# PSUM operands for VectorE in gather passes, and GpSimd adding the step sums of two capsule passes

## What was changed

Capsule passes 2 and 3: the message buffers go from two to four; ScalarE copies each step's sum out of one of four PSUM banks into SBUF, and GpSimd, not VectorE, adds it to the block, three steps behind its message. The queue that loads z returns a slot after the step's message, not after its sum. In all gather passes the index row of the one-hot and the per-node factors lie in PSUM, and window results that lay in SBUF between two VectorE operations stay in PSUM. The PSUM banks are shared out anew; in the mean pass two products now take turns in one bank.

```diff
-        msg = sb("msg", [P, 2, TILES * P])
+        msg = sb("msg", [P, 3, TILES * P])
-        ps_c = [psum(f"ps_c{i}", [P, TILES * P]) for i in range(2)]
-        ps_t = [bank[:, :].bitcast(bf16)[:, 0:TILES * P] for bank in ps_c]
+        ps_c = psum("ps_c", [P, TILES * P])
+        beside = psum("beside", [P, 512])
+        ps_t = [bank[:, :].bitcast(bf16)[:, 0:TILES * P] for bank in (ps_a, ps_b)]
+        iota_p = beside[:, 0:P]
+        dinv_p = beside[:, P:P + NB]
+        rdeg_p = beside[:, P + NB:P + 2 * NB]
+        one_p = beside[:, 2 * P:2 * P + 1]
+        share_p = [beside[:, 3 * P + i * TILES * CAPS:3 * P + (i + 1) * TILES * CAPS] for i in range(2)]
+        caps_p = ps_c[:, 0:GROUP * CAPS]
+        edge_h = ps_c[:, :].rearrange("p (t f) -> p t f", f=P)
...
+        messages_at = [msg[:, i, :] for i in range(3)] + [before[:, :, :].rearrange("p g n -> p (g n)")]
+        sums_out = [m[:, 0:P] for m in (next_row, next_block)] + [iota[:, 0:P], iota[:, P:2 * P]]
+        four_sums = (ps_sum[0], ps_sum[1], ps_a, ps_b)
+        caps_sums = {CAPS1: ps_sum, CAPS2: four_sums, CAPS3: four_sums}
...
-                    sp.wait_ge(step_summed, in_range(key) + (1 + STEPS * p))
+                    sp.wait_ge(msg_ready if p in (CAPS1, CAPS2, CAPS3) else step_summed,
+                               in_range(key) + (1 + STEPS * p))
                     sp.sem_inc(slot_free, 1)
...
                 def body(s, k, chunk, have):
+                    if have(0):
+                        make(s, k, chunk)
+                    if have(3):
+                        add(s.back(3), k - 3, chunk(3))
+
+                def add(s, k, chunk):
...
+                    pool.wait_ge(step_added, s + G)
+                    pool.wait_ge(sum_out, s + (G + 1))
+                    to = x_flat[:, ds(place, P)]
+                    nc.gpsimd.tensor_tensor(to, sums_out[k % len(sums_out)], to, ALU.add)\
+                      .then_inc(step_added, 1)
...
-                    pool.wait_ge(step_summed, s + (G - 1))
+                    pool.wait_ge(step_summed, s + (G + 1 - len(messages_at)))
                     pool.wait_ge(share_ready, s + (G + 1))
-                    message(nc.gpsimd, k % 2, chunk(0), k % HOTS).then_inc(msg_ready, 1)
+                    message(nc.gpsimd, k % len(messages_at), chunk(0), prob_n[:, k % HOTS, :]).then_inc(msg_ready, 1)
...
+                    if p != CAPS1 and have(4):
+                        act.wait_ge(step_summed, s + (G - 3))
+                        act.wait_ge(step_added, s + (G - 7))
+                        nc.scalar.activation(sums_out[k % len(sums_out)], four_sums[k % len(four_sums)][:, 0:P],
+                                             ACT.Copy).then_inc(sum_out, 1)
...
-                V.tensor_tensor(win_sum, product_of(s, m, age), per_feature(bias, GROUP), ALU.add)\
+                product = product_of(s, m, age)
+                V.tensor_tensor(product, product, per_feature(bias, GROUP), ALU.add)\
                  .then_inc(win_biased, UNROLL)
...
-                                       in1=iota[:, 0:P].unsqueeze(1).to_broadcast([P, TILES, P]),
+                                       in1=iota_p.unsqueeze(1).to_broadcast([P, TILES, P]),
                                        op0=ALU.add, op1=ALU.is_equal).then_inc(hot_ready, 1)
...
-                                lambda into: V.tensor_tensor(into, acc[:, win, :], rows(dinv, win), ALU.mult))
+                                lambda into: V.tensor_tensor(into, acc[:, win, :], rows(dinv_p, win), ALU.mult))
...
-                        message(V, two, chunk(2), two).then_inc(msg_ready, 1)
+                        message(V, two, chunk(2), share_p[two]).then_inc(msg_ready, 1)
...
-                                lambda into: V.tensor_scalar(into, acc[:, win, :], 1.0, None, ALU.mult))
+                                lambda into: V.tensor_tensor(
+                                    into, acc[:, win, :], one_p.unsqueeze(2).to_broadcast([P, GROUP, P]),
+                                    ALU.mult))
...
-                    V.tensor_tensor(win_sum, win_h, per_feature(GA, GROUP), ALU.mult)\
+                    V.tensor_tensor(edge_h, edge_h, per_feature(GA, GROUP), ALU.mult)\
                      .then_inc(win_biased, UNROLL)
...
-                    V.tensor_tensor(win_rows, win_sum, h[:, win, :], ALU.add).then_inc(win_rows_ready, UNROLL)
+                    V.tensor_tensor(win_rows, edge_h, h[:, win, :], ALU.add).then_inc(win_rows_ready, UNROLL)
```

More of the change, by code:

```diff
@@ L167, in build @@
         win_in = wide[:, 0, :, :]
-        win_sum = wide[:, 1, :, :]
         win_t = wide_t[:, 0, :, :]
@@ L223, in build @@
         step_added = sem("step_added")
+        sum_out = sem("sum_out")
         win_read = sem("win_read")
@@ L369, in build @@
         assert GROUPS % 2 == 1 and UNROLL % HOTS == 0
+        messages_at = [msg[:, i, :] for i in range(3)] + [before[:, :, :].rearrange("p g n -> p (g n)")]
+        sums_out = [m[:, 0:P] for m in (next_row, next_block)] + [iota[:, 0:P], iota[:, P:2 * P]]
         def message(eng, buf, chunk, shares):
             return eng.tensor_tensor(
-                msg[:, buf, :].rearrange("p (c d) -> p c d", d=CAP_DIM),
+                messages_at[buf].rearrange("p (c d) -> p c d", d=CAP_DIM),
                 ring_flat[:, ds(ring_at(chunk), TILES * P)].rearrange("p (c d) -> p c d", d=CAP_DIM),
-                prob_n[:, shares, :].unsqueeze(2).to_broadcast([P, TILES * CAPS, CAP_DIM]), ALU.mult)
+                shares.unsqueeze(2).to_broadcast([P, TILES * CAPS, CAP_DIM]), ALU.mult)
         hot_pairs = [hots[:, i, :, :] for i in range(HOTS)] + \
@@ L591, in body, with make @@
                 def body(s, k, chunk, have):
+                    if have(0):
[3 more added lines that the diff above has]
+                def add(s, k, chunk):
+                    place = block_of(s, chunk) * P
+                    if not s.fixed:
+                        place = pool.snap(place)
+                    if s.fixed and s + 0 == 0:
+                        pool.wait_ge(acc_started, PIECES * (m + 1))
+                    pool.wait_ge(step_added, s + G)
[3 more added lines that the diff above has]
+                      .then_inc(step_added, 1)
+                def make(s, k, chunk):
                     if k % 2 == 0:
@@ L600, in body @@
                             .to_broadcast([P, 2 * TILES, CAPS]), ALU.mult).then_inc(share_ready, 2)
-                    pool.wait_ge(step_summed, s + (G - 1))
+                    pool.wait_ge(step_summed, s + (G + 1 - len(messages_at)))
                     pool.wait_ge(share_ready, s + (G + 1))
-                    message(nc.gpsimd, k % 2, chunk(0), k % HOTS).then_inc(msg_ready, 1)
-                over_steps(pool, ENGINE.Pool, body, 0, LONG)
+                    message(nc.gpsimd, k % len(messages_at), chunk(0), prob_n[:, k % HOTS, :]).then_inc(msg_ready, 1)
+                over_steps(pool, ENGINE.Pool, body, 3, LONG)
             for n, p in enumerate(GATHERS):
@@ L660, in multiply @@
                     pe.wait_ge(win_out, at + STEPS * m)
+                if m == 2:
+                    pe.wait_ge(win_rows_ready, at + (STEPS - UNROLL))
                 for t in range(GROUP):
@@ L671, in turn_rows @@
                 for t in range(GROUP):
-                    last = nc.tensor.transpose(ps_c[0][:, t * P:(t + 1) * P], win_h[:, t, :], ident[:, :])
+                    last = nc.tensor.transpose(ps_c[:, t * P:(t + 1) * P], win_h[:, t, :], ident[:, :])
                 last.then_inc(row_turned, UNROLL)
@@ L677, in multiply_rows, with sum_step @@
                 pe.wait_ge(row_copied, at + UNROLL)
-                if not starts(s, age):
-                    pe.wait_ge(win_rows_ready, at + STEPS)
+                following = at + (STEPS * 2 + 2 * UNROLL)
+                pe.wait_ge(win_out, min(following, STEPS * 3) if at.fixed else following)
                 for t in range(GROUP):
-                    last = nc.tensor.matmul(ps_c[1][:, t * P:(t + 1) * P], lhsT=row_t[:, t, :],
+                    last = nc.tensor.matmul(ps_b[:, t * P:(t + 1) * P], lhsT=row_t[:, t, :],
                                             rhs=WE[:, :], start=True, stop=True)
                 last.then_inc(row_mm, UNROLL)
-            def sum_step(s, k, p, rows, sums=ps_sum):
+            def sum_step(s, k, p, rows, sums=ps_sum, read=step_added):
                 pe.wait_ge(hot_ready, s + (1 + STEPS * p))
                 if not (s.fixed and s + STEPS * p < len(sums)):
-                    pe.wait_ge(step_added, s + (STEPS * p + 1 - len(sums)))
+                    pe.wait_ge(read, s + (STEPS * p + 1 - len(sums)))
                 for t in range(TILES):
@@ L706, in body @@
                         turn_rows(s, 13)
-                    if p == MEAN and on(k, 14) and have(14):
-                        multiply_rows(s, 14)
-                over_steps(pe, ENGINE.PE, body, 14 if p == MEAN else 8, reach=0)
```

(49 more changed lines are left out.)

## The program it belongs to

```python
h = relu(layernorm(x)); x = x + gcn_conv(gcn_conv(h, W1, b1), W2, b2)
h = relu(layernorm(x)); x = x + capsules(h)      # 8 capsules of 16
h = relu(layernorm(x)); x = x + relu(mean_of_neighbours(h) @ W + b)
h = relu(layernorm(x)); x = x + edge_layer(h, edge_attr)
return x

def capsules(x):
    xc = l2norm(x.reshape(n, 8, 16))
    z = xc[src]
    u = xc
    for _ in range(3):
        p = softmax(einsum('ecd,ecd->ec', z, u[trg]))
        u = l2norm(segment_sum(z * p[:, :, None], trg) + xc)
    return u.reshape(n, 128)

def edge_layer(H, edge_attr):
    h = gelu(concat([H[src], edge_attr]) @ W1 + b1)
    x = H + segment_sum(h @ W2 + b2, dst)
    return layernorm(x) * gamma + beta
```

## Baseline

| What | Value |
|---|---|
| median of 3 runs | 6468.09 us |
| profiled execution: its time, its span | 6477.16 us, 6475.4 us |
| busy: TensorE, VectorE, ScalarE, GpSimd | 60%, 61%, 27%, 70% of the span |
| gathers into the far ring: count, shortest, median, longest | 3136, 940 ns, 947 ns, 12292 ns |
| gathers into the z ring: count, shortest, median, longest, mean | 784, 940 ns, 947 ns, 2653 ns, 1006 ns |
| idle time of GpSimd before gathers that ended with its own issue | 954.7 + 238.4 us |
| granted TensorE clock, mean of the span | 0.771 of full speed |

### Profiler output for the unedited kernel

The page is one execution under the profiler, slowest core; times in us unless marked ns, Lnnn a source line. Parts: engine busy times, 40 slices in busy tenths (PEclk is TensorE's granted clock), DMA queues, the critical chain, the costliest instruction groups (busy, mean ns, idle before and its releaser), DMA issues. The chain is left out here.

```text
span 6475.4 us, 124195 instructions
## 1 busy us (share of the span) xinstructions
PE 3888.7 (60%) x27584; PEld 3387.0 (52%) x27585; DVE 3938.3 (61%) x10115; ACT 1749.6 (27%) x3856; POOL 4556.3 (70%) x4723
## 2 busy tenths in 40 slices
PE   2555555555555476667668868845555554656565
PEld 1444444444445365555568868845455553444444
DVE  6333333455555577777788888874555555666666
ACT  1000000111111333333343343321111114444444
POOL 6777776777777677777646645637777776777775
PEclk9666666666666687877789989977877776878787
DMA  3222222222222355555567757732222221222221
GB/s 118 66 65 66 66 65 64 61 66 66 66 66 67 105 168 162 164 163 164 159 194 241 240 175 237 242 119 63 67 68 67 68 66 46 66 67 66 67 66 57
DMA packets 446427, 691.27 MB, mean 107 GB/s; under 512 B 89517, under 2 KB 204474, under 8 KB 446218
## 3 DMA queue, kind: packets, MB, share of 16 engines
q0 software_dynamic: 127936, 263.97, 15.8%
q10 hardware_dynamic: 210816, 255.92, 12.5%
q1 hardware_dynamic: 107594, 170.62, 7.8%
HBM read 504.02 MB, written 186.12 MB: 107 GB/s over the span
## 5 line engine op out<-in xcount | busy, mean ns | idle before, releaser
L620 POOL DMA_INDIRECT u_parts<-table,src x3136 | 3135.8, 1000 | 1096.3 <-issue 954.7
L691 PE MATMUL ps_sum<-msg,onehot 128*128 128x128 f32 x7808 | 1206.5, 303 | 167.1 <-DVE x L1184 64.2
L691 PEld LDWEIGHTS ps_sum<-msg,onehot 128*128 128x128 f32 x7808 | 1092.0, 213 | 356.1 <-issue 156.0
L1169 DVE SCALAR_TENSOR_TENSOR onehot<-dst,minus_row,iota 128x512 f32<-128x512 f32 x1220 | 914.8, 751 | 432.8 <-issue 274.6
L691 PE MATMUL ps_u<-u_parts,onehot 128*128 x2928 | 622.1, 382 | 817.5 <-SPq L484 745.2
L691 PEld LDWEIGHTS ps_u<-u_parts,onehot 128*128 128x128 f32 x2928 | 546.1, 280 | 884.7 <-issue 884.6
L620 POOL DMA_INDIRECT ring<-table,src x784 | 788.8, 1006 | 275.8 <-issue 238.4
L691 PE MATMUL ps_sum<-u_parts,onehot 128*128 x2928 | 582.2, 361 | 662.3 <-SPq L484 513.2
L691 PEld LDWEIGHTS ps_sum<-u_parts,onehot 128*128 128x128 f32 x2928 | 509.2, 262 | 743.8 <-issue 743.8
L792 ACT ACTIVATE wide_t<-ps_a 128x512 f32<-128x512 f32 x244 | 144.6, 593 | 2211.7 <-PE ps_a L653 2155.3
L1421 DVE TENSOR_TENSOR zu<-ps_u,ring 128x512 f32<-128x512 f32 x732 | 504.8, 690 | 349.5 <-PE ps_u L733 169.6
(11 more groups left out here) (168 smaller groups left out, 5558.0 us busy)
## 6 DMA issues: line engine op xcount, KB each, us to landing
ring<-z_rows SPq DMA_DIRECT2D x392, 256.0 KB, 3.3
hots<-hot_rows ACTq DMA_DIRECT2D x248, 256.0 KB, 3.2
hot_rows<-hots ACTq DMA_DIRECT2D x244, 256.0 KB
u_parts<-table,src POOLq DMA_INDIRECT x3136, 2.5
z_rows<-ring SPq DMA_DIRECT2D x196, 256.0 KB
table<-hots ACTq DMA_DIRECT2D x122, 256.0 KB
wide<-hot_rows ACTq DMA_DIRECT2D x120, 256.0 KB, 3.3
wide_t<-hot_rows ACTq DMA_DIRECT2D x120, 256.0 KB, 3.6
```

Source lines behind the costliest of these rows:

```text
L620: nc.gpsimd.indirect_dma_start(out=slot(p, c % slots)[:, t * P:(t + 1) * P], out_offset=None, in_=tables[p], in_offset=bass.IndirectOffset ...
L691: last = nc.tensor.matmul(sums[k % len(sums)][:, 0:P], lhsT=onehot[:, k % HOTS, t, :], rhs=rows(t), start=(t == 0), stop=(t == TILES - 1))
L1169: V.scalar_tensor_tensor(out=onehot[:, k % HOTS, :, :], in0=per_row(dst[:, ds(chunk * TILES, TILES)], [P, TILES, P]), scalar=minus_row0[:, ...
```

## Measured

Run time went down by 2.8%.

The changed kernel takes 6288.09 us, the median of 4 runs (6286.61 to 6290.3); the kernel before takes 6469.95 us in the 4 runs beside them. The ratio is 0.9722, with a 95% interval of 0.9705 to 0.9739: 181.9 us less. The profiled execution has a span of 6287.2 us, 188.2 us less than that of before, whose own run was a little above its median.

The account below looks back on a forecast made before the run. The prediction took GpSimd to set the time in the five gather passes, and PE and GpSimd to hold capsule passes 2 and 3. Its sum was 6468 - 150 (gathers) - 70 (capsule steps) = 6248 us, range 6160 to 6340.

Parts of the forecast that it names:

- The side: Whole kernel: the change makes it faster by over 0.2%, given a chance of 0.94.
- the main mechanism: Gather passes: a gather started during two-SBUF-operand VectorE work takes 1.34 us, with one operand in PSUM 0.95.
- allowance for what would stay: Gather passes: of about 212 us excess, large operations at capsule and edge pass starts and tiny statistics operations keep part.
- the capsule term: Capsule passes 2 and 3: 0.15 us a step less over 488 steps, about 70 us.
- 150 us of it back, all on the path: Five gather passes: 150 us of the gathers' excess of about 212 us comes off the kernel's time.
- GpSimd sets the time in all five gather passes: Gather passes: GpSimd's 3,920 gathers, issued one after another about 0.3 us apart, set the time.
- about 1.85 us a step: Capsule passes 2 and 3: a step falls from about 2.0 us to this, held by PE and GpSimd.
- The way to end slower: Gathers keep their length and capsule steps need 2.15 us: about 6540 us; slower by over 0.2% had chance 0.04.

## Review

### Why the prediction was right, and where its steps missed

The prediction was 6248 us with a range of 6160 to 6340; 6288 us was measured. The side and the main mechanism held. Wrong were the path in one of the five gather passes, where GpSimd did not set the time (in the total, too high an allowance for what would stay made up for it), and the size of the capsule term: it makes 36 of the 40 us between 6248 and 6288.

**The cause of the gain.** The prediction said that a gather of GpSimd becomes long when it starts while VectorE works on two SBUF operands, and that one operand in PSUM ends this. That is what happened. The mean far gather went from 1,000 to 949 ns and the gathers together from 3924.6 to 3723.7 us. With the PSUM operands alone the kernel took 6320.3 us, 147.9 us less than before; with every other part of the change alone it took 6434.0, 34.1 less; together they took 181.9 us off. Putting one operand of one operation, the one-hot's index row, back into SBUF made the kernel 79 us slower (one run, 6367.5 us). The Trainium skill, in SBUF — State Buffer, section Who interferes with whom, says that a VectorE instruction with two SBUF inputs contends with a GpSimd instruction that reads SBUF, and one with at most one SBUF input outside the two-port modes does not. The gather reads its list of rows from SBUF, and the traces agree with both halves: 1.40 us for a gather started in a one-hot with both in SBUF, 0.94 or 0.95 for gathers started in operations of the same length with one in PSUM.

**The first missed step: "150 us of it back, all on the path".** As a total it held by two errors that cancel. The excess over the median was taken as 212 us, of which some 60 would stay, with the large operations at the starts of passes and with tiny statistics operations. The gathers in fact lost 201 us; what stays, over 945 ns each, is 19 us, all of it with the large operations. The statistics operations held nothing: before the change the gathers that started in them carried 0.3 us in all. And not all of it is on the path: the two convolutions, capsule pass 1 and the mean pass got 42.3, 41.0, 42.4 and 28.0 us shorter, 153.7 in all, while the edge pass, whose gathers lost 48 us, got 0.9 us shorter. So the statement that GpSimd sets the time in all five gather passes failed for this one. Its consumers, a round through VectorE, ScalarE and TensorE, take 17.07 us for four steps before and after; which of the three engines sets that round was not tested. The sign was there before the change, but not where the prediction looked: between its gathers GpSimd waited for nothing but its own issue in that pass, which looks like a pass held by gathers; but its gathers fed four steps in 16.8 us, just ahead of the consumers' 17.07, and over the 61 rounds of the pass that small lead did not fill the ring of 14 chunks. With the edge pass's operands put back into SBUF its gathers took 47.8 us more and the kernel 6289.1 us instead of 6288.1. A producer that never waits shows that it isn't held up, not that the end waits for it; after the change it does wait, 11.9 us for ring slots, and the pass's tail from the last gather's start grew from 47 to 85 us.

**The second missed step: capsule passes 2 and 3 at "about 1.85 us a step", 70 us.** Measured was 1.89 us and, with the norms between, 33.6 us. The forecast took the start of the pass at 2.0 us a step; over a whole pass it was 1.96. So 0.07 us a step came back where 0.15 were counted on. GpSimd's add takes 456 ns, not the estimated 400, but that explains little: with the add cut to 251 ns the step fell only to 1.86 us, 15 us in all. TensorE is the engine nearest to full, busy 1.75 us a step before (354 of 400 us) and 1.72 after (364 of 400), so about 0.2 us a step was the most to be had while its own work stays, and 0.07 of it went. The forecast left TensorE 0.1 us idle a step, taking the waits as removed; only one of them was. In 400 us TensorE had waited 26.7 us for VectorE's add and 14.7 for GpSimd's messages; after the change the first is gone and the second is 25.6. With GpSimd's add cut to a quarter it stayed at 26, so what makes the messages late is not the length of that add, and it remains open. Putting the add back on VectorE while keeping four message buffers, four sum banks and early slots took 6303.8 us, so those buffers, banks and slots gave about half of the capsule gain and moving the add away the other half.

**The way to end slower.** The condition that VectorE's PSUM forms hold up gathers too was wrong: after the change no gather that starts inside one of them takes more than 0.04 us over 945 ns, and their mean is at 944. The chain over ScalarE and GpSimd didn't cost what it was feared to: 1.89 us a step, not 2.15.

### What to carry to other kernels

Where GpSimd issues gathers back to back, look in the timeline at what VectorE does when a long one starts; if it reads two SBUF tensors, move the small repeated one (an index row, a column of factors, a product that just came out of TensorE) to PSUM, which costs VectorE nothing here (0.75 us before and after). Count such a gain pass by pass, and for each pass measure the consumers' own round first: a producer that never waits may still run just ahead of its consumers. When work is moved off an engine, reckon with no more than the idle time of the engine that is busiest, here TensorE's 0.2 us a step, whatever the moved instruction took; here a third of that came back.

### What the runs showed of the hardware

- **When a gather is held.** In the trace of before, gathers that start with 0.5 to 0.6 us of a one-hot left are 0.42 us longer than 945 ns, with 0.3 to 0.4 us left 0.22 us, with less than 0.1 us left 0.001 us: about what is left of the operation less 0.13 us. The 149 that start with 0.7 us or more left, all within 0.1 us of the one-hot's own start, are not longer. With the index row alone back in SBUF, a gather that is already running when a one-hot starts, and did not itself start in another, isn't either (under 0.002 us in the mean, one that a large operation held left out). This fits one short read near the gather's start that waits for the operation to end; the read itself is not in the trace.
- **Short operations back to back can hold a gather for their whole run.** At the start of the edge pass VectorE runs 52 operations of two SBUF operands without a gap, each only about 0.35 us long. Of the two gathers that start in the run, the first gets through in 1.03 us and the second takes 12.29, until the run is over (timeline of the changed kernel; before the change they took 1.00 and 12.29). What let the first one through is not shown:

```profile
5216.48 13.74 DVE L1547 SCALAR_TENSOR_TENSOR x<-BO,deg,x 128x128 f32<-128x128 f32 x52 [14.07 <-ACT x L920]
5217.40 1.03 POOL L654 DMA_INDIRECT u_parts<-table,src  x1 [0.30 <-issue]
5218.74 12.29 POOL L654 DMA_INDIRECT u_parts<-table,src  x1 [0.30 <-issue]
```

- **One source can do it too.** With the edge pass's copy of a window written as a tensor_scalar from SBUF to SBUF (0.43 us), 52 gathers that started in it were 0.15 us longer in the mean. None of the three gathers that started in the 5.6 us fill of `acc` was.
